# A mixture-of-experts layer with an attention branch: plain gathers, a new order at the start of the experts' loop, and logits from both parts of the gate's weights in one product

### Which function is being tuned?

```python
xn = layernorm(x)                                     # [8, 256, 256]
h = layernorm(xn) * ln_w + ln_b
Q, K, V = split(h @ W_in + b_in, 3)                   # rope on one half of Q and K
A = sum over the sequence of (K / |K|) * V
s = (A * Q) @ W_out + b_out + xn
probs = softmax(xn @ gate_weight.T)                   # 8 experts
top 2 experts of each token, weights normalised to sum 1
y = sum over the two of weight * (silu(gate) * up) @ down_e.T
        # gate, up = split(xn @ gate_up_e.T, 2), each 512 wide
out = x + s * silu(y)
```

### What was edited?

In the head, the high and low parts of the gate's weights lie side by side, so that one product of the high tokens gives the logits of both; a product with two stacked identities adds the two when they are turned. VectorE normalises three of the eight batches in ScalarE's place, and the products that shift the projection's weights are started in PE's early waits. The exponential of the routing weights moves from GpSimd to ScalarE, one reciprocal from GpSimd to VectorE, and the slots of the rows are computed ahead of a rotation. Before the loop, the first block of rows is turned between the two projections of the last batch, and the second between the first job's gate and up products. Readiness of an expert's weights is told in two parts: gate and up, and down, for which PE has a wait of its own. In the tail all 32 gathers are plain; VectorE adds the two rows of a token ahead of silu, and the input with the bias is added by PE in the projection (by VectorE for the first two batches), each batch in a bank of its own.

```diff
@@ -34,9 +34,11 @@
 POOL_TILES = 12
...
-OUT_BANKS = (7, 5)
+OUT_BANKS = (7, 5, 0, 1, 2, 3, 4, 6)
@@ -45,7 +47,9 @@
 FIRST_LOW = {1: (0,), 2: (1,), 3: (2,), 4: (3,), 5: (4,), 6: (5,)}
-ADD_AFTER = {1: range(0, 4), 2: range(4, 8), 3: range(8, 12), 4: range(12, 16)}
+REST_AFTER = {2: (0, 1), 3: (2, 3), 4: (4, 5), 5: (6, 7)}
+REST_DVE = (0, 1)
...
         free = (E - 2) % RW
-        y_lo = tiles_of(gu_h[:, free, :, :], KD, 2 * I) + tiles_of(gu_l[:, free, :, :], KD, 2 * I)
-        y_hi = tiles_of(dn_h[:, free, :, :], KI, D)
-        y_pairs = [g[:, free, k, :].bitcast(F32)[:, n:n + 2 * D] for g in (gu_h, gu_l) for k in range(KD)
-                   for n in range(0, 2 * I, 2 * D)]
+        y_lo = [g[:, free, k, :].bitcast(F32)[:, n:n + D] for g in (gu_h, gu_l) for k in range(KD)
+                for n in range(0, 2 * I, D)]
+        y_lo_pairs = [g[:, free, k, :].bitcast(F32)[:, n:n + 2 * D].rearrange("p (t d) -> p t d", t=2)
+                      for g in (gu_h, gu_l) for k in range(KD) for n in range(0, 2 * I, 2 * D)]
+        y_hi = [xs[:, t, :] for t in range(NT)]
...
+        LEAD = 2
+        gate = st_gu[:, :, :].rearrange("p k c -> p (k c)").rearrange("p (n t d) -> p n t d", n=GATES, t=2)
@@ -338,23 +339,25 @@
             sp.wait_ge(s_first_lo, FIRST_GU)
+            sp.sem_inc(s_ready, 1)
             sp.dma_start(st_gu[:, :, :], w_gu[:, 1, :, :]).then_inc(s_stgu1, 16)
             sp.sem_inc(s_all, 1)
             sp.wait_ge(s_jobs, 1)
+            rows_needed = [sp.value_load(needed[0:1, j:j + 1], min_val=1, max_val=2) for j in range(AHEAD_LOADS)]
             for n in range(NT // SWAPS):
                 sp.wait_ge(s_scat_lo[n], 16 * SWAPS)
             def early_load(j):
-                sp.wait_ge(s_all, sp.value_load(needed[0:1, j:j + 1], min_val=1, max_val=2))
+                sp.wait_ge(s_all, rows_needed[j])
                 load(j, j % 2)
             for j in range(2):
                 early_load(j)
             sp.wait_ge(s_first_lo, FIRST_PARTS)
-            sp.sem_inc(s_ready, 1)
+            sp.sem_inc(s_ready_dn, 1)
             sp.dma_start(st_dn, w_dn[:, 1, :, :]).then_inc(s_stdn1, 16)
             for j in range(2, AHEAD_LOADS):
                 early_load(j)
@@ -414,11 +415,9 @@
             def weights():
-                m2, larger, ahead, more, ex = (rt[:, n, :] for n in (2, 4, 5, 6, 7))
+                larger, ahead, more, ex = (rt[:, n, :] for n in (4, 5, 6, 7))
                 pool.wait_ge(s_ahead, 1)
-                link(pool.tensor_tensor(ex, base_e[:, 0:1].broadcast_to([P, NT]), m2, ALU.pow))
-                link(pool.tensor_scalar(larger, ex, 1.0, None, ALU.add))
-                link(pool.tensor_tensor(larger, larger, minus1[:, 0:1].broadcast_to([P, NT]), ALU.pow))
+                pool.wait_ge(s_share, 1)
                 link(pool.tensor_tensor(ex, ex, larger, ALU.mult))
                 link(pool.tensor_tensor(more, larger, ex, ALU.subtract))
@@ -477,12 +476,13 @@
                 if e + 1 < E:
                     pool.dma_start(staged, src[:, e + 1, :, :]).then_inc(s_st, 16)
-            def add_input(tiles):
+            def rest(k):
+                two = slice(2 * k, 2 * k + 2)
                 pool.wait_ge(s_bout, 16)
-                pool.wait_ge(s_xn_act, NT - POOL_TILES)
-                for t in tiles:
-                    pool.tensor_tensor(ss[:, t, :], xn[:, t, 0:D], bout[:, :], ALU.add).then_inc(s_biased, 1)
+                pool.tensor_tensor(xn[:, two, 0:D], xn[:, two, 0:D],
+                                   bout[:, :].rearrange("p (a d) -> p a d", a=1).broadcast_to([P, 2, D]),
+                                   ALU.add).then_inc(s_rest, 1)
             def out_weights():
@@ -505,10 +505,11 @@
                 if e >= RW:
                     pool.wait_ge(s_down, ended(e - RW) + CREDIT)
                 split_part(e, st_gu[:, :, :], s_stgu1, s_stgu, gu_h, gu_l, w_gu)
+                pool.sem_inc(s_ready, 1)
                 split_part(e, st_dn, s_stdn1, s_stdn, dn_h, dn_l, w_dn)
-                pool.sem_inc(s_ready, 1)
-                if e in ADD_AFTER:
-                    add_input(ADD_AFTER[e])
+                pool.sem_inc(s_ready_dn, 1)
+                for k in REST_AFTER.get(e, ()):
+                    rest(k)
                 if e == 1:
                     out_weights()
                 if e >= E - XA_PIECES:
@@ -531,16 +532,9 @@
             stored(E - 1)
             pool.wait_ge(s_stored, 2)
             for t in range(NT):
-                if t < ADDED:
-                    pool.wait_ge(s_lo[t], 16)
-                    pool.indirect_dma_start(
-                        y_lo[t], None, given,
-                        bass.IndirectOffsetOnAxis(slots_i[:, 1, t:t + 1], axis=0),
-                        compute_op=ALU.add).then_inc(s_hi[t], 16)
-                else:
-                    pool.indirect_dma_start(
-                        y_hi[t - ADDED], None, given,
-                        bass.IndirectOffsetOnAxis(slots_i[:, 1, t:t + 1], axis=0)).then_inc(s_hi[t], 16)
+                pool.indirect_dma_start(
+                    y_hi[t], None, given,
+                    bass.IndirectOffsetOnAxis(slots_i[:, 1, t:t + 1], axis=0)).then_inc(s_hi[t], 16)
...
-            normalise(0); normalise(1)
-            act.wait_ge(s_gc, 1)
-            act.activation(wg_h[:, :, :], wgc[:, :, :], ACT.Copy).then_inc(s_wgs, 1)
-            normalise(2); normalise(3)
-            turned_high(0)
+                act.activation(lT[:, q, :], bank[5 + q % 2][0:2 * E, :], ACT.Copy).then_inc(s_lT, 1)
             act.wait_ge(s_lnd, 1)
             act.activation(lnd_b[:, :, :],
                            lnd[:, :].rearrange("p (k a) -> p k a", a=1).broadcast_to([P, KD, P]),
                            ACT.Copy, scale=1.0 / D).then_inc(s_lndb, 1)
+            normalise(0); normalise(1)
+            act.wait_ge(s_gc, 1)
+            act.activation(wg_h, wgc[:, :, :], ACT.Copy).then_inc(s_wgs, 1)
+            normalise(2); normalise(3)
+            turned_high(0)
             turned_high(1)
             normalise(4); normalise(5)
-            normalise(6); normalise(7)
             turned_high(2)
             normalise(8); normalise(9)
             turned_high(3)
             logits_out(0)
-            normalise(10); normalise(11)
+            normalise(12); normalise(13)
             turned_high(4)
-            normalise(12); normalise(13)
             turned_high(5)
             act.wait_ge(s_wf, 1)
             act.activation(win_h[:, :, :], winf[:, :, :], ACT.Copy).then_inc(s_wh, 1)
+            turned_high(6)
             logits_out(1)
-            normalise(14); normalise(15)
-            turned_high(6)
             turned_high(7)
             logits_out(2)
             logits_out(3)
@@ -651,11 +642,16 @@
             for u in range(TPB):
                 copy_right(0, 0, u)
             norms(0, 0)
+            act.activation(unused[:, 1:2], ones[:, 0:1], ACT.Exp)
+            act.wait_ge(s_second, 1)
+            act.activation(rt[:, 7, :], rt[:, 2, :], ACT.Exp).then_inc(s_ex, 1)
+            act.activation(unused[:, 2:3], ones[:, 0:1], ACT.Sqrt)
             for b in range(B - 1):
                 copy_right(b + 1, (b + 1) % 2, 0)
-                copy_right(b + 1, (b + 1) % 2, 1)
                 if b == B - 2:
                     turned(0, 0, bank[7])
+                copy_right(b + 1, (b + 1) % 2, 1)
                 mix(b)
                 norms(b + 1, (b + 1) % 2)
                 if b < 2:
@@ -703,18 +699,10 @@
                 result(j, j % 2, j // 2)
             def gates(k):
-                if 2 * k < ADDED:
-                    for t in (2 * k, 2 * k + 1):
-                        act.wait_ge(s_hi[t], 16)
-                    y = y_pairs[k]
-                else:
-                    act.wait_ge(s_f, k - ADDED // 2 + 1)
-                    y = bank[k % GATES][:, :]
-                past(act, s_o, k - GATES + 1)
-                act.activation(gate[:, k % GATES, :], y, ACT.Silu).then_inc(s_g, 1)
-            act.wait_ge(s_ready, E)
+                act.wait_ge(s_sum, k + 1)
+                here = gate[:, k % GATES, :, :]
+                act.activation(here, here, ACT.Silu).then_inc(s_g, 1)
             for k in range(NT // 2):
                 gates(k)
@@ -747,19 +738,20 @@
                     pe.wait_ge(s_wgl, 1)
                 pe.wait_ge(s_hTl, 2 * q + 2)
                 past(pe, s_lT, q - 1)
-                n = 0
+                o = bank[5 + q % 2]
+                tokens = [[a[:, 2 * q:2 * q + 2, :, k, :] for k in range(KD)] for a in (hT_h, hT_l)]
+                pe.matmul(o[0:2 * E, :], wg[:, 0, :], tokens[0][0], start=True, stop=False)
                 for k in range(KD):
-                    for a, c in ((hT_h, wg_h), (hT_l, wg_h), (hT_h, wg_l)):
-                        ins = pe.matmul(bank[5 + q % 2][0:E, :], c[:, k, :], a[:, 2 * q:2 * q + 2, :, k, :],
-                                        start=(n == 0), stop=(n == 3 * KD - 1))
```

(200 more changed lines are left out.)

27 lines of the change are left out of this document (9 added, 18 removed).

### What did one profiled run look like?

How to read it: one execution, slowest core, us unless ns; L and a number is a source line. 1 busy time by engine, 2 the same in 40 slices (tenths; PEclk the granted TensorE clock), 3 DMA queues, 4 the chain that set the end, 5 groups by cost and what they waited for, 6 DMA issues and landing times.

```text
span 306.6 us, 6457 instructions
## 1 busy us (share of the span) xinstructions
PE 282.0 (92%) x1708; PEld 242.5 (79%) x1709; DVE 149.4 (49%) x371; ACT 122.8 (40%) x289; POOL 218.0 (71%) x187
## 2 busy tenths in 40 slices
PE   7698896999699899999999999999999999998943
PEld 6354785889579788989889898888989888888832
DVE  2774799989533333343433334333333433324853
ACT  3675254566533334334343433434343343432021
POOL 4479977777779999749799479159349337788860
PEclk9999999999779999999999999999999999999985
DMA  6999992346732633613615615614711425446862
GB/s 203 374 352 366 390 385 73 113 136 215 223 121 68 201 110 80 231 57 89 235 52 190 189 53 190 206 54 135 246 52 53 139 73 169 138 93 107 193 162 83
DMA packets 33535, 50.59 MB, mean 165 GB/s; under 512 B 3057, under 2 KB 28913, under 8 KB 32498
## 3 DMA queue, kind: packets, MB, share of 16 engines
q1 hardware_dynamic: 26704, 30.17, 30.2%
q0 software_dynamic: 6528, 20.19, 22.7%
q10 hardware_dynamic: 290, 0.08, 0.2%
HBM read 28.21 MB, written 22.21 MB: 164 GB/s over the span
## 4 chain that ended last, share of the span: by engine, by line
PE 51%; POOL 28%; issue 8%; DMA 5%; DVE 4%; ACT 1%; POOLq 1%; SPq 1%; DVEq 0%; ACTq 0%
PE bank L885 27%; PE bank L905 13%; POOL rows L438 10%; PE bank L894 4%; POOL gu_h L536 4%; DMA xs<-in_x 3%; POOL gu_h L528 2%; POOL gu_l L528 2%; POOL gu_l L536 2%; PE bank L855 2%; PE bank L982 2%; POOL gu_l L476 2%; PE bank L820 1%; DMA dn_h<-given,slots_i 1%; POOL gu_h L464 1%
## 5 line engine op out<-in xcount | busy, mean ns | idle before, releaser
L885 PE MATMUL bank<-gu_h,parts_j 128*128 x312 | 103.0, 411 | 2.6 <-issue 1.8
L885 PEld LDWEIGHTS bank<-gu_h,parts_j 128*128 128x128 f32 x312 | 56.8, 192 | 13.9 <-issue 3.0
L885 PE MATMUL bank<-gu_l,parts_j 128*128 x156 | 62.4, 400 | 0.0
L1214 DVE TENSOR_TENSOR parts_j<-bank,parts_j 128x512 fp32r<-128x512 f32 x39 | 27.0, 692 | 66.6 <-ACT parts_j L681 66.6
L905 PE MATMUL bank<-dn_h,parts_j 128*128 x312 | 56.5, 279 | 1.6 <-DVE parts_j L1214 1.6
L1208 DVE SCALAR_TENSOR_TENSOR work_j<-bank,wrow,work_j 128x512 f32<-128x512 f32 x39 | 29.3, 751 | 53.8 <-PE bank L885 53.8
L905 PEld LDWEIGHTS bank<-dn_h,parts_j 128*128 128x128 f32 x312 | 50.2, 188 | 5.4 <-issue 1.8
L686 ACT ACTIVATE work_j<-bank 128x256 f32<-128x256 f32 x39 | 15.0, 384 | 86.5 <-PE bank L905 86.5
L464 POOL TENSOR_TENSOR gu_h<-st_gu,ones 128x2048 fp32r<-128x2048 f32 x7 | 25.2, 3600 | 32.4 <-PE bank L905 32.4
L905 PE MATMUL bank<-dn_l,parts_j 128*128 x156 | 43.7, 280 | 0.0
L438 POOL DMA_INDIRECT rows<-xn,slots_i x32 | 31.6, 987 | 10.4 <-issue 8.5
(11 more groups left out here) (159 smaller groups left out, 448.0 us busy)
## 6 DMA issues: line engine op xcount, KB each, us to landing
st_gu<-in_w_gu POOLq DMA_DIRECT2D x6, 1024.0 KB, 5.2
rows<-parts_j SPq DMA_DIRECT2D x1, 5304.0 KB, 23.7
xg<-rows SPq DMA_DIRECT2D x39, 136.0 KB, 2.1
given<-parts_j SPq DMA_DIRECT2D x1, 4992.0 KB, 22.0
given<-work_j SPq DMA_DIRECT2D x39, 128.0 KB
work_j<-in_w_dn POOLq DMA_DIRECT2D x6, 512.0 KB, 4.2
st_gu<-in_w_gu SPq DMA_DIRECT2D x2, 1024.0 KB, 15.4
work_a<-in_x POOLq DMA_DIRECT2D x4, 512.0 KB, 4.8
```

What stands on the lines that cost most here:

```text
L885: ins = pe.matmul(bank[2 * up + u][:, :], a[:, u, k, :], c, start=(n == 0), stop=(n == 3 * KD - 1))
L1214: dve.tensor_tensor(dT_l[:, u, :, :], bank[4][:, :], dT_h[:, u, :, :].bitcast(F32), ALU.subtract).then_inc(s_dT, 1)
```

### How fast was the old version?

| what | before |
|---|---|
| median of 3 runs | 308.28 us (308.23 to 309.29) |
| the profiled execution's own time | 308.4 us |
| its span in the profile | 306.6 us |
| mean granted PE clock | 0.972 of full |
| busy: PE, DVE, ACT, POOL | 282.0, 149.4, 122.8, 218.0 us |
| 39 jobs, one after the other on PE | about 4.86 us each |

### Faster or slower?

Faster: a run takes 3.5% less time than it did.

The changed kernel takes 298.0 us against 308.37 us in the first comparison, ratio 0.9646 (95% interval 0.9611 to 0.9681), and 296.05 against 308.45 us in a second one, ratio 0.9573 (0.9499 to 0.9647). The traces shown of it are of an execution of 297.99 us, span 296.1 us.

What follows compares the result with a forecast made beforehand. PE was taken to bound head and loop, GpSimd's gathers then a serial finish the tail; 6.2 + 1 + 8.8 = 16 us, from 308.3 to 292.5 us, 8 in 10 between 288 and 299 us.

Steps and rivals of the forecast that it cites:

- the head: Before the projections: 2 us gained by fewer logit products and VectorE's normalisations, 1 us given back to slots; 1 us net.
- the tail: Behind the last job: plain gathers save 7.0 us, one VectorE addition replacing PE's last sums 1.8 us; together 8.8 us.
- the loop's start: First expert products: 2.4 us of waits, 3 us of slow clock and 0.8 us waiting for expert 1's weights; together 6.2 us.
- the reserve: Behind the last job: PE's projection might end after the gathers, named as a reason for a time higher in the range.
- the order of the turns: Before and at the first expert products: earlier row turns take off about 2.4 us of waits and 3 us of slow clock.
- The weights of expert 1: In the experts' loop: ready once gate and up are split, with two powers off GpSimd, PE's wait goes: 0.8 us.
- way to the other side: In 39 jobs: the wait ahead of each down product costs PE 0.45 us, 17.6 us in all, giving 310 us; slower 0.04.

### Why was the prediction right in direction and range, and wrong in the head?

The forecast was 292.5 us, from 288 to 299, as a sum of 8.8 us in the tail, 6.2 us at the loop's start and 1 us net in the head (16.0 us, which from 308.3 us would be 292.3 us). The kernel went from 308.4 to 298.0 us, and to 296.05 us in a second comparison. The tail and the loop's start came out in kind, 1.2 and 0.7 us short; the head came out as a loss. That the total still fell into the range is in part luck, as jobs shorter by 2.6 us in all, which nobody forecast, made up for half of the head's loss.

**Main cause of the gain: the tail.** The forecast took the gathers for the path there: twelve adding ones of 1.54 us become plain ones of 0.96 us, each with 0.30 us of issue, and sums on PE go. With the new tail alone the old kernel became 6.8 us faster (ratio 0.9779, 0.9701 to 0.9858), and in the changed kernel the stretch behind PE's last job went from 28.2 to 20.6 us. Forecast was 8.8 us. For the missing 1.2 us the forecast had only the reserve that the projection might end after the gathers. It counted six new identity products on PE; there are twelve, two for each of six batches, and each takes 0.43 us, 5.2 us in all. The last gather is issued at 287.2 us and VectorE has summed its rows by 290.9 us, but PE's last product ends at 292.1 us. VectorE, which got the sums, is as late: it goes from the pair of tiles before to the last one without a gap.

```profile
291.54 0.69 DVE L1254 TENSOR_TENSOR work_a<-work_a,st_gu 128x512 f32<-128x512 f32 x1
292.17 0.69 DVE L1252 TENSOR_TENSOR st_gu<-bank,st_gu 128x512 f32<-128x512 f32 x1
```

So PE and VectorE both set the end now, and no run shows that cheaper identity products alone would shorten it.

**Second cause: the order of the turns.** The forecast said that turning the first two blocks of rows earlier takes two waits off PE (1.14 and 1.75 us) and keeps the clock up. With the turns put back, both waits came back (1.15 and 1.75 us), and products behind them took 1.05 us a pair instead of 0.62; job 0 came 3.2 us later, and the time was 3 to 5 us above the changed kernel's. This step was right in kind; its size of 5.4 us (2.4 of waits, 3 of clock) was too large. Against the kernel before, PE gains 4.4 us on this stretch. Of the waits 1.7 us went, not 2.4, as waits of 0.69 and 0.49 us remain in their place; the other 2.7 us go with the clock, which was 0.50 to 0.57 from 82 to 88 us before and is 1.00 from 76 to 95 us in the changed kernel. With the turns put back the clock was low for a shorter time (0.50 from 88 to 91 us), and the loss was 3.2 us.

**The weights of expert 1.** The forecast let telling gate and up ahead of down save PE's wait of 0.8 us. The wait did go: the job that held it took 5.93 us before and takes 4.78 us now, 1.1 us less. With one readiness for all weights the time was the same (295.39 us), and that job took 5.06 us. But in that execution the scatters had begun 4 us earlier than in the changed kernel's trace: GpSimd had split all of expert 1 at 102.0 us, 3.1 us earlier than before, and PE reached job 0 2.2 us earlier, so that little was left to wait for. In the changed kernel's trace down is split at 106.1 us, 1.0 us after PE has begun the expert's first gate product, and with the slots of the rows computed where they were before, 4.5 us after; there the split readiness is what let PE pass (an estimate from these times, with no run for it). So what it is worth depends on how early the scatters begin. The forecast's way to the other side, that the new wait ahead of each down product costs 0.45 us a job, did not come: a job takes 4.78 us with that wait and without it. In the changed kernel's own trace the scatters began no earlier than before (49.34 and 48.92 us), although two powers of 3 us each had gone from GpSimd: it waited 3.94 us for the slots, and they came late with the head.

**The step that failed: the head.** The forecast was 2 us gained by fewer products and by VectorE's help, and 1 us given back where the slots delay a rotation. Measured is a loss of 5.2 us at batch 5, and of 2.2 us in an execution in which the clock was full from 24 to 36 us. Two parts add up to the 5.2 us, the clock (3.2 us) and the slots (1.9 us), and the gain of 2 us that should have stood against them was not there.
- The products. A round of logits lost two of six products, 0.45 us. But the logits of both parts are now turned by a product with two stacked identities, recorded as eight instructions and 0.98 us a round, where four turnings took 0.34 us, 0.64 us less. So a round is 0.2 us longer at full clock, not shorter, and there are four of them; the forecast had no term for the turning.
- The clock. In the trace of the changed kernel PE was granted 0.56 of full speed from 24 to 30.7 us and 0.74 up to 36 us, while the old kernel's trace shows 1.00 up to 36 us; behind a wait of 1.49 us for VectorE at 22.7 us the products were slow. The same PE program in another execution, of the kernel with one readiness for all weights, had 1.00 from 24 to 36 us and began its projection 2.7 us, and batch 0's mix 4.0 us earlier, which is 0.7 us ahead of the old kernel; its clock had fallen earlier, from 18 to 22 us. So the new head is worth 0.7 us where the clock is full from 22 us on, not 2, and loses 3.2 us where it falls later. That the new head causes the fall isn't shown: with the old head in the changed kernel the time was the same (ratio 0.9599 against 0.9573), and there too the clock fell, to 0.75, and batch 0's mix began at 43.48 us, against 44.16 us.
- The slots. Moved ahead of a rotation they occupy VectorE from 45.3 to 48.4 us, and PE waits 3.3 us for the products behind it. From batch 0 to batch 5 PE loses 1.9 us against the old kernel; with the slots put back 1.5 us of that came back, as the wait moved one batch on instead of going away. The forecast had 1 us.

**Not forecast: shorter jobs.** 39 jobs took 4.86 us each before and 4.78 us in the changed kernel, 2.6 us in all. That is not from a wait: PE is busy throughout. Taking away the one new wait in the loop left 4.78 us, and moving the slots, which leaves PE's program as it is, gave 4.83 us. The changed kernel itself, without an edit, gave 4.78 us in one execution and 4.83 us in another, at full clock in both, so 0.05 of the 0.08 us come and go with the same code. Both traces with the old loop have 4.86 us. What sets it stays open.

### What carries over to other kernels?

Where an engine issues a row of transfers at the end, price each by its issue as well as its landing, and see who is next in line: the twelve cheaper gathers freed 7 us, but only until PE's projection and VectorE, to which the additions had been moved, ended last. Where one product takes the place of another operation, price what stands behind it too: each round of logits saved 0.45 us of products and paid 0.64 us for turning the result. Work put ahead of another on a nearly full engine must be priced by who waits for the other: the slots' 3.1 us on VectorE, which before the change was busy for 13.1 of the 14 us from 36 to 50 us, showed up as 3.3 us on PE, while the scatters that they brought 1.9 us forward were waited for by nobody, as gate and up alone already let PE go on. A few short products moved into waits are worth little beside what the granted clock does in the same stretch, so look at that clock in several executions before crediting or blaming the code.

### What did the runs show of the hardware?

The granted clock of one and the same PE program differed from execution to execution: 0.56, 0.85 and 1.00 from 24 to 30.7 us in three traces, with first projections at 32.5, 30.9 and 29.8 us and spans of 296.1, 293.7 and 293.3 us. The three kernels differ only behind this stretch, but PE's waits ahead of it were not the same: the one for VectorE near 22 us was 1.49 and 1.48 us in the first two, and in the third there was none, its clock having been 0.50 to 0.68 from 18 to 22 us. What sets the moment of the fall stays open.

An identity product of 128 x 256 float32 values is recorded as two instructions and costs 0.43 us in PE's chain at full clock, 3.6 times a product of the split parts of that shape (six of which take 0.71 us):

```profile
290.56 0.43 PE bank L841 x2
291.00 0.71 PE bank L838 x6
```

The exponential on ScalarE brought two table loads, 1.28 us each, both in time that ScalarE had idle:

```profile
40.91 1.28 ACT L646 ACT_TABLE_LOAD   x1
42.21 0.20 ACT L646 ACTIVATE unused<-ones 128x1 f32<-128x1 f32 x1
42.32 0.20 ACT L648 ACTIVATE rt<-rt 128x16 f32<-128x16 f32 x1
42.53 1.28 ACT L649 ACT_TABLE_LOAD   x1
```

The Trainium skill, in "ScalarE: Activation LUTs", section "What ACT_TABLE_LOAD costs", gives about 1283 ns for a load; the trace agrees, with 1.28 us. The same section adds a drain of about 1380 ns to each switch; this trace shows none, as the next operation begins 0.02 us behind the load.
